# One block for router and experts, shared weights split once, shared tiles transposed from the token buffer

**Profiler page.** The page is one execution under the profiler, slowest core; times in us unless marked ns, Lnnn a source line. Parts: engine busy times, 40 slices in busy tenths (PEclk is TensorE's granted clock), DMA queues, the critical chain, the costliest instruction groups (busy, mean ns, idle before and its releaser), DMA issues. The chain is left out here.

```text
span 1028.1 us, 18791 instructions
## 1 busy us (share of the span) xinstructions
PE 932.0 (91%) x6447; PEld 855.4 (83%) x6447; DVE 719.9 (70%) x1315; ACT 520.2 (51%) x1013; POOL 226.7 (22%) x166
## 2 busy tenths in 40 slices
PE   4998699997859998999999999975899689999998
PEld 3887599996458998999999999962788567899988
DVE  3446699995359885887888878858588575656555
ACT  3343233332237665777777767623455353454543
POOL 6220132221005680034222332240122000000000
PEclk9998999999659998999999999977799899999999
DMA  8920000000067867577776777434000100000002
GB/s 305 271 94 1 1 1 1 1 1 1 4 223 267 278 227 291 207 227 239 234 217 204 226 239 230 84 64 130 1 1 1 62 22 21 22 21 21 20 1 82
DMA packets 54278, 116.70 MB, mean 114 GB/s; under 512 B 7668, under 2 KB 40150, under 8 KB 45910
## 3 DMA queue, kind: packets, MB, share of 16 engines
q1 hardware_dynamic: 43894, 103.73, 29.8%
q0 software_dynamic: 8160, 10.26, 5.2%
q10 hardware_dynamic: 2176, 2.10, 0.6%
HBM read 91.35 MB, written 22.62 MB: 111 GB/s over the span
## 5 line engine op out<-in xcount | busy, mean ns | idle before, releaser
L139 PE MATMUL e_ps_h<-e_xh,e_w1h 128*128 128x256 f32 x496 | 143.5, 289 | 2.5 <-DVE e_w1l L1653 2.5
L140 PE MATMUL e_ps_h<-e_xl,e_w1h 128*128 128x256 f32 x496 | 140.5, 283 | 0.0
L141 PE MATMUL e_ps_h<-e_xh,e_w1l 128*128 128x256 f32 x496 | 140.4, 283 | 0.0
L140 PE MATMUL e_ps_o<-e_w2l,e_hh 128*128 128x256 f32 x496 | 139.4, 281 | 0.0
L139 PE MATMUL e_ps_o<-e_w2h,e_hh 128*128 128x256 f32 x496 | 139.3, 281 | 0.0
L141 PE MATMUL e_ps_o<-e_w2h,e_hl 128*128 128x256 f32 x496 | 139.3, 281 | 0.0
L1669 POOL DMA_INDIRECT accumulated<-m_yo,m_token x46 | 84.2, 1831 | 217.2 <-ACT m_yo L1789 204.3
L1770 ACT ACTIVATE e_hf<-e_ps_h,e_b1s 128x256 f32<-128x256 f32 x248 | 103.7, 469 | 38.4 <-PE e_ps_h L141 35.9
L962 POOL TENSOR_TENSOR at_pr<-at_pr,at_inv 128x1168 f32<-128x1168 f32 (+2 forms) x48 | 58.6, 1234 | 229.8 <-DVE at_inv L909 229.8
L139 PEld LDWEIGHTS e_ps_h<-e_xh,e_w1h 128*128 128x128 f32 x496 | 95.6, 193 | 3.0 <-DVE e_w1l L1653 3.0
L140 PEld LDWEIGHTS e_ps_h<-e_xl,e_w1h 128*128 128x128 f32 x496 | 95.6, 193 | 0.0
(11 more groups left out here) (294 smaller groups left out, 2538.3 us busy)
## 6 DMA issues: line engine op xcount, KB each, us to landing
e_w1s<-in_m_w SPq DMA_DIRECT2D x31, 1024.0 KB, 4.9
e_w2s<-in_m_w SPq DMA_DIRECT2D x31, 1024.0 KB, 7.0
slots_in<-zero SPq DMA_DIRECT2D x23, 258.0 KB, 9.5
e_xin<-slots_in SPq DMA_DIRECT2D x23, 258.0 KB, 4.9
as_wk<-in_a_wk SPq DMA_DIRECT2D x2, 1024.0 KB, 9.6
as_wv<-in_a_wv SPq DMA_DIRECT2D x2, 1024.0 KB, 12.4
X<-in_x SPq DMA_DIRECT2D x1, 2048.0 KB, 21.0
accumulated<-zero SPq DMA_DIRECT2D x8, 256.0 KB, 6.5
```

Source lines behind the costliest of these rows:

```text
L139: nc.tensor.matmul(out, lh, rh, start=start, stop=False)
L140: nc.tensor.matmul(out, lh, rl, start=False, stop=False)
L141: return nc.tensor.matmul(out, ll, rh, start=False, stop=stop)
```

**Old kernel.**

| | us |
|---|---|
| median of 3 runs (lowest, highest) | 1031.82 (1018.0, 1035.13) |
| the profiled execution: its own time, its span | 1029.89, 1028.1 |
| busy in the span: TensorE, VectorE, ScalarE, GpSimd | 932.0, 719.9, 520.2, 226.7 |
| mean granted TensorE clock of the span | 0.947 |
| TensorE busy in 290 to 300 us, and the granted clock there | 1.97 of 10.00, 0.50 |
| TensorE busy in 320 to 380 us | 58.68 of 60.00 |
| TensorE busy in 380 to 400 us, and the granted clock there | 14.00 of 20.00, 0.83 |
| TensorE busy in 400 to 640 us | 240.00 of 240.00 |

**Computes.**

```python
logits = relu(xf @ Wr1 + br1) @ Wr2 + br2          # router, 8 experts
gates = softmax(logits)
tg, ti = top_k(gates, 2)
tg = softmax(tg / 2)
out = silu(xf @ Ws1 + bs1) @ Ws2 + bs2             # shared expert, all tokens, 256 -> 1024 -> 256
for e in range(8):
    h = silu(xf @ We1[e] + be1[e]) @ We2[e] + be2[e]
    out = out + sum(tg * (ti == e))[:, None] * h
```

**Patch.** The router loses its block and runs at the head of the experts' block; its results use the experts' PSUM. The router's second bias is added by VectorE over all logits instead of by one matmul for each row tile. Twelve of the 16 aggregations of the layer norm, and the table load for the square root, move into the last steps of the attention. The shared weights are loaded and split once, between the chunks of the router. Shared tiles are transposed by TensorE straight from `m.xn`, with no copy to `xin`, and TensorE's first nine steps are unrolled. TensorE counts the choices after the first layer of tile 0 and no longer ahead of it, and VectorE numbers them and computes the slots back to back. Routed tiles keep their work; their weights have a count of their own (`unit`).

```diff
+            if static and NT - 3 <= t < NT:
+                wait(dve, s_bn, t)
+                aggregate(4 * (t - NT + 3))
...
-        for t in range(NT):
-            nc.vector.bn_aggr(g.mv[:, t, :], g.stats[:, t, :]).then_inc(s_aggr, 1)
+        aggregate(12)
+        dve.wait_ge(s_aggr, NT)
...
+        nc.scalar.preload_act_table(ACT.Sqrt)
...
-                            nc.tensor.matmul(ps_l[:, c * CT + a, :], hid[:, c % 2, ts], r2[:], start=True, stop=False)
-                            last = nc.tensor.matmul(ps_l[:, c * CT + a, :], g.ones[0:1, :], rb2[:], start=False, stop=True)
...
+    def sync(self, sp):
+        w = self.w
+        for dst, src in ((self.r1[:], w["r1"]), (self.rb1[:], w["rb1"]), (self.r2[:], w["r2"]),
+                         (self.rb2[:, 0, :], w["rb2"].to_broadcast([P, E]))):
+            sp.dma_start(dst, src).then_inc(self.s_w, 16)
...
+                last = nc.tensor.matmul(self.ps_l[:, c * CT + a, :], self.hid[:, c % 2, a * P:(a + 1) * P], self.r2[:],
+                                        start=True, stop=True)
+            last.then_inc(self.s_lg, 1)
...
+        transpose(0)
+        transpose(1)
+        between(pe)
+        pe.wait_ge(self.s_w, 16 * 4)
...
+            between(dve, c)
+        dve.wait_ge(self.s_w, 16 * 4)
+        dve.wait_ge(self.s_lg, chunks)
+        link = self.chain.link
+        link(dve, v.tensor_tensor(self.lg[:], self.ps_l[:], self.rb2[:].to_broadcast([P, NT, E]), ALU.add))
+        link(dve, v.tensor_reduce(self.mx[:], self.lg[:], AX.X, ALU.max))
+        v.tensor_tensor(self.sh[:], self.lg[:], self.mx[:].to_broadcast([P, NT, E]), ALU.subtract).then_inc(self.s_sh, 1)
...
+        if is_shared(j, shared):
+            return slice(E, E + 1)
+        return bass.ds(eng.value_load(one(m.eid[0:1, :], j), min_val=0, max_val=NE - 1), 1)
...
+    def high_w1(act, u, q):
+        wait(act, s_w1d[q], arrived(u, q))
+        nc.scalar.copy(w1h[:, q, :], w1s[:, q, :]).then_inc(s_w1h, 1)
...
+        def step(j, q):
+            static = isinstance(j, int)
+            if not static or j < J:
+                e = expert(sp, j, False)
+                wait(sp, s_w1l, unit(j) - 1)
+                load_w1(e, unit(j), 1 - q)
+                wait(sp, s_xlo, j - 1)
+                if static and j == S:
+                    sp.wait_ge(m.s_sc, 16 * NT * TOPK)
+                rows = g.xs.rearrange("(j a p) d -> j p a d", p=P, a=ROWS)
+                rows = rows[j - S] if static else rows[bass.ds(j - S, 1)].rearrange("j p a d -> p (j a) d")
+                sp.dma_start(xin[:, q], rows).then_inc(s_xl[q], 16)
+            if not static or S < j <= J:
+                e = expert(sp, j - 1, False)
+                wait(sp, s_w2l, unit(j - 1) - 1)
+                load_w2(e, unit(j - 1), q)
...
+        router.sync(sp)
+        load_w1(slice(E, E + 1), 0, 0)
+        load_w2(slice(E, E + 1), 0, 0)
+        sp.dma_start(b1s[:], w["b1"].rearrange("e p m -> p e m")).then_inc(s_b1, 16)
...
+        steps(sp, step, S + 1, J + 1, (S + 3, J - 2))
...
+                    direct = static and j + 1 < S
+                    if direct:
+                        pe.wait_ge(router.s_xn, ROWS * (j + 2))
...
+                        wait(pe, s_xl[1 - q], rows_in(j + 1, 1 - q))
...
+                    common = is_shared(j, shared)
+                    wq = 0 if common else 1 - q
+                    wait(pe, s_w1l, 1 if common else unit(j) + 1)
+                    wait(pe, s_xlo, j + 1)
...
+        router.tensor(pe, lambda eng: make(True)(-1, 1))
         make(True)(0, 0)
...
+        router.count(pe, ps_c)
         make(True)(1, 1)
...
-        step(-1, 1)
-        router.count(pe, ps_c)
-        step(0, 0)
-        step(1, 1)
         pe.wait_ge(router.s_num, 1)
-        steps(pe, step, 2, J + 1)
+        for j in range(2, S + 1):
+            make(True)(j, j % 2)
+        steps(pe, make(False), S + 1, J + 1, (S + 1, J - 2))
...
-                    nc.scalar.copy(w1h[:, 1 - q, :], w1s[:, 1 - q, :]).then_inc(s_w1h, 1)
-                    wait(act, s_tr, j + 2)
-                    nc.scalar.copy(xh[:, 1 - q], ps_x[:, 1 - q]).then_inc(s_xh, 1)
+                    if not is_shared(j + 1, shared):
+                        if not static or j > S - 1:
+                            wait(act, s_m1, MP * j)
+                        high_w1(act, unit(j + 1), q)
+                    high_x(act, j + 1, 1 - q)
...
+        def between(eng, c):
+            if c == 1:
+                high_w1(eng, 0, 0)
+            if c == 2:
+                high_x(eng, 0, 0)
+
+        router.scalar(act, between)
+        nc.scalar.preload_act_table(L.func)
+        make(True)(0, 0)
+        nc.scalar.preload_act_table(ACT.Exp)
         router.gate(act)
         nc.scalar.preload_act_table(L.func)
-        steps(act, make(True), 0, 3, (3,))
+        make(True)(1, 1)
+        make(True)(2, 0)
         act.wait_ge(router.s_eid, 1)
-        steps(act, make(True), 3, S + 1, (3, S + 1))
...
-                if static and j == -1:
+                if static and j == 0:
                     router.number(dve, ps_c)
-                if static and j == 0:
                     router.slots(dve)
                 if not static or j + 1 < J:
-                    wait(dve, s_m2, j)
-                    wait(dve, s_w2d[1 - q], arrived(j + 1, 1 - q))
-                    nc.vector.tensor_copy(w2h[:, 1 - q, :], w2s[:, 1 - q, :]).then_inc(s_w2h, 1)
-                    low_w2(dve, j + 1, 1 - q)
+                    if not is_shared(j + 1, shared):
+                        if not static or j > S - 1:
+                            wait(dve, s_m2, j)
+                        high_w2(dve, unit(j + 1), q)
+                        low_w2(dve, unit(j + 1), q)
             return step

...
+        def between(eng, c):
+            if c == 1:
+                low_w1(eng, 0, 0)
+            if c == 2:
+                high_w2(eng, 0, 0)
+                low_x(eng, 0, 0)
+            if c == 3:
+                low_w2(eng, 0, 0)
+
+        router.vector(dve, between)
         router.choose(dve)
-        steps(dve, make(True), -1, S + 1, (3, S - 1))
+        steps(dve, make(True), 0, S + 1, (3, S - 1))
         steps(dve, make(False), S + 1, J + 1, (S + 3, J - 2))
...
-            router.logits()
...
```

More of the change, by code:

```diff
@@ L913, in step, with aggregate @@
                     nc.vector.tensor_tensor(pl[:, cs], probs_t[:, cs], ph[:, cs], ALU.subtract).then_inc(s_plo, 1)
+            if static and NT - 3 <= t < NT:
+                wait(dve, s_bn, t)
+                aggregate(4 * (t - NT + 3))
+        def aggregate(t0):
+            for t in range(t0, t0 + 4):
+                nc.vector.bn_aggr(g.mv[:, t, :], g.stats[:, t, :]).then_inc(s_aggr, 1)
         nc.vector.memset(pr[:, :, L.cols:], 0.0).then_inc(s_pad, 1)
@@ L1406, in __init__ @@
         self.s_k, self.s_eid = sem(T + "slots"), sem(T + "tile_experts")
[L1408 to L1414, removed]
-        with ExitStack() as ctx:
[L1416 to L1454, removed]
-                            nc.tensor.matmul(ps_l[:, c * CT + a, :], hid[:, c % 2, ts], r2[:], start=True, stop=False)
-                            last = nc.tensor.matmul(ps_l[:, c * CT + a, :], g.ones[0:1, :], rb2[:], start=False, stop=True)
[L1457 to L1511, removed]
@@ new lines, in __init__, with staging @@
+        self.s_w, self.s_xn, self.s_t = sem(T + "weights"), sem(T + "xn"), sem(T + "transposed")
+        self.s_xt = [sem(f"{T}x_copied{k}") for k in range(DK)]
+        self.s_r1, self.s_relu, self.s_lg = sem(T + "hidden"), sem(T + "relu"), sem(T + "logits")
+        self.s_sh, self.s_ids = sem(T + "shifted"), sem(T + "token_numbers")
+        self.sh = t8("sh")
+        self.deviation = InverseDeviation(nc, g, sem, T + "ln")
+    CT, RH = 4, D // 4
+    def staging(self, nc):
+        T, CT, RH = self.T, self.CT, self.RH
+        with ExitStack() as ctx:
+            sb = lambda name, shape: ctx.enter_context(nc.sbuf_tensor(T + name, shape, FP))
+            self.xt = sb("xt", [P, 2, DK, CT * P])
+            self.r1, self.rb1, self.r2, self.rb2 = sb("r1", [P, DK, RH]), sb("rb1", [RH, 1]), sb("r2", [RH, E]), sb("rb2", [P, 1, E])
+            self.hid, self.lg = sb("hid", [RH, 2, CT * P]), sb("biased_logits", [P, NT, E])
@@ new lines, in tensor, with transpose, second @@
+    def tensor(self, pe, between):
+        nc, g, m, CT = self.nc, self.g, self.m, self.CT
+        chunks = NT // CT
+        def transpose(c):
+            pe.wait_ge(self.s_xn, CT * (c + 1))
+            for k in range(DK):
+                wait(pe, self.s_xt[k], c - 1)
+            for k in range(DK):
+                for a in range(CT):
+                    last = nc.tensor.transpose(self.ps_x[:, c % 2, k, a * P:(a + 1) * P],
+                                               m.xn[:, c * CT + a, k * P:(k + 1) * P], g.ident[:])
+            last.then_inc(self.s_t, 1)
+        def second(c):
+            pe.wait_ge(self.s_relu, c + 1)
```

(177 more changed lines are left out.)

59 lines of the change are left out of this document (18 added, 41 removed).

**Predicted.** TensorE bounds the routed tiles, so the gain is their earlier start: 101 minus 85 is 16 us, plus 6 before the logits, 22 us off 1031.8; predicted 1010 us, 8 times in 10 between 998 and 1023.

**After the run.** The kernel now needs 3.6% less time.

The changed kernel takes 984.85 us, the median of 10 runs (980.5 to 993.62), against 1032.26 us of 10 runs before (1016.58 to 1036.34): 47.4 us less by the medians. Single executions of one kernel lie up to 23 us apart, so the ratio, 0.964 with a 95% interval of 0.9572 to 0.9709, is taken over the faster runs of each kernel (those within 1.5% of its fastest), whose means are 986.95 and 1023.79 us, 36.8 us apart. The profiled execution took 984.91 us with a span of 983.2 us, 44.9 us less than before.

The account below looks back on a forecast made before the run.

Parts of the forecast that it names:

- 16 us from there to the first routed tile: Shifted logits to first routed transposes: 101 us before, 85 us expected after, so 16 us gained.
- direction and place: Gain between first attention and first routed tile, 22 us; faster by over 2% 0.68, within 2% 0.27, slower 0.05.
- 1 to 2 us behind the shifted logits: First expert matmul, 13 us behind the logits before, would come 1 to 2 us behind them.
- the rows: Head of the shared tiles: TensorE's two waits for rows, 10.8 us, since rows now come straight from the token buffer.
- 6 to 7 us up to the logits: Router's second matmuls are the chain; bias matmuls leaving, statistics and a table load moved ahead gain 6 to 7 us.
- the 16 bias matmuls at their own time: Router: 16 pairs of about 0.31 us leave TensorE, so 5 us.
- some 83 us of work: Shared tiles on TensorE: some 83 us of work, ending about 84 us behind the logits.
- the scatter: 32 issues estimated 10 us shorter without VectorE's subtractions; slots about 20 us behind the logits instead of 29.
- two equal chains: Behind the logits, shared tiles end after about 84 us and routed rows arrive after 82 to 85 us, level.
- they run the same matmuls as before: Routed tiles, bounded by TensorE, keep their matmuls; the gain has to come from when the first one starts.

**Why the prediction was too cautious.**

**The main cause.** TensorE reached the first routed tile earlier: its transposes came at 355.92 us instead of 390.35, 34.4 of the 44.9 us between the spans. Behind that stand three parts of the change. The router's bias matmuls leave TensorE: when they alone return, 9.4 us come back up to the logits and 2.6 behind them. The shared weights are ready when the logits are: when their load alone is put behind the logits, the first routed transposes come 10.2 us later. VectorE no longer splits weights for every shared tile: when that work alone returns it is 11.2 us, and with the work shrunk to one column in the kernel before, 6.3 us go. These sizes are read inside traces. By device time none of the three runs on the changed kernel stands apart from the whole change: they took 0.9639, 0.9574 and 0.9669 of the kernel before against 0.964, each with an interval of about 0.01 to either side. What the times do show is the sum: with all three undone, and the bias buffers where they had been, the kernel took 1016.95 us, 0.9951 of the kernel before (0.9911 to 0.999), so these four hold nearly all of the gain.

The forecast had 6 us up to the logits, 16 us from there to the first routed tile and nothing behind it. The traces give 10.6, 23.8 and 10.5 us.

**Right: direction and place, but for half a reason.** The forecast, 1010 us, put most of the gain before the first routed tile, where it was. The first expert matmul was said to come 1 to 2 us behind the shifted logits, and came 0.82 behind. The reason given was the rows, for which TensorE had waited 10.8 us. With the rows direct but the weights loaded only behind the logits, that matmul came 9.46 us behind them: the early weights, which the forecast did not count, were needed too. Whether early weights alone would have done it was not tried.

**Wrong: 6 to 7 us up to the logits.** It was 10.6, of which 9.4 lie between the router's head and the logits; the other 1.2 us lie ahead of it, where executions differ by more. The sum took the 16 bias matmuls at their own time, 5 us, and 1 to 2 us for the early statistics and table load, and left out the clock. Before, the router ran at a mean granted clock of 0.74 although TensorE was busy for 28.27 of 28.30 us, and 512-column matmuls behind the bias matmuls took 3.26 us for the two of a chunk, 1.93 in the changed kernel. With the bias matmuls back alone, the mean granted clock was 0.74 again and the way from the router's head to the logits 9.4 us longer: they brought the lower of the two levels, 1.2 GHz, with them.

**Wrong: "some 83 us of work" in the shared tiles.** It was 76.2 us up to the first routed transposes. The 83 us had been read off the old trace from first matmul to the stop (81.7 us by its rows) and taken as work, though they held 2.5 us of waits for split weights and a start at half the clock, granted 0.50 from 301 to 307 us. With the bias matmuls back alone, where the shared tiles started at 0.50 too, they took 78.4 us. The Trainium skill ("TensorE: Matmul & The Clock Gate", "Loop structure matters more than you think") says that a long wait for DMA between matmuls sends them back to the low clock; the trace agrees behind the 6.0 us wait for slots, 1.00 up to 384 us and 0.50 from 390 to 396. At the head of the shared tiles such a wait is not the whole story: the clock had already fallen, to 0.67 on average, from 286 to 289 us, while TensorE was busy, and stayed at 0.50 through the gap.

**Half right: the scatter.** It was said to lose 10 us of 67.4 as VectorE's subtractions left; it lost 22.2. With the splits shrunk to one column in the old kernel, and all loads kept, it took 51.5 us, so the splitting work accounts for 15.9; most of the rest is the wait for pieces to land, 6.84 us down to 2.06, which went with the weight loads and the row copies (no run parts the two) and not with VectorE's work. This mis-sizing counted. The forecast took two equal chains, TensorE's tiles (84 us) and the scattered rows (82 to 85 us), so both had to be shorter for 77.0 us. In the changed kernel the load of the first routed rows was started 64.8 us behind the logits:

```profile
343.68 0.38 SPq L1739 DMA_DIRECT2D e_xin<-slots_in  x1
```

With 12.2 us more of scatter, as forecast, and the 4.8 us that such a load takes at the median, the rows would have come about 82 us behind the logits (an estimate), and TensorE would have waited for them. The Trainium skill ("SBUF — State Buffer", "Who interferes with whom") says that a VectorE instruction with two SBUF inputs contends with a GpSimd instruction that reads SBUF, but infers that descriptor generation is spared. The trace agrees with the first and not with the second: with VectorE's splitting put back in the changed kernel, single issues took up to 2.62 us beside 128 x 2048 subtractions of two SBUF operands and 0.97 us without, and the measurement decides.

**Wrong: "they run the same matmuls as before", so no gain in the routed tiles.** The instructions are the same and the stretch is still 6.9 us shorter. 4.1 us come from the order of two allocations: with the bias buffers moved behind the hidden values, and nothing else changed, the tile went from 11.54 back to 11.72 us. The other 2.8 us match the half clock behind the vanished wait for slots: with the splits shrunk in the old kernel, that wait went and the routed stretch fell from 260.95 to 258.2 us.

**Not settled.** 3.6 us behind the last routed transposes were not tried; in kernels that differ from the changed one only ahead of them that stretch took 371.5 to 374.9 us, so part of it can be spread. Nor were the direct transposes, the unrolled code and the early statistics by themselves; together they stand behind what is left when the four parts are undone, half a per cent of the time. The unrolled code did not make TensorE wait for instructions: its waits marked "issue" sum to 0.5 us between 250 and 400 us.

**What to carry to other kernels.**

When a stretch of the old trace is used as work in a sum, take out its waits and its low-clock part first. When a wait for one input goes, look what else was not ready by then: the weights held the first expert matmul as well as the rows. Price a removed instruction with the clock of its neighbours as well as its own time. Long VectorE subtractions from SBUF beside GpSimd's indirect DMAs cost those DMAs a quarter to 30% of their rate here (32 took 67.4 us against 51.5 in the old kernel and 63.4 against 45.2 in the new one), so work that can be done once should be done before they start.

**What was not expected of the hardware.**

The place of buffers in SBUF changed TensorE's rate here. With 9504 bytes in each partition of bias buffers ahead of the hidden values, a routed tile took 11.54 us in the changed kernel and in three kernels made from it; with them behind, 11.72 us, in the changed kernel as in the kernel before, at a granted clock of 1.00 in all. With nothing but that place changed, the spacing of matmuls moved from 113.7 to 118.3 ns in the second layer, whose stationary operand is the hidden values, and by 0.5 ns in the first. Why is open.

TensorE's clock fell to the lower level without a pause in its records. With the bias matmuls back, TensorE was busy 28.23 of the 28.40 us of the router's stretch; the granted clock was 1.00 from 272 to 284 us and 0.50 from 285.5 us to the end. What TensorE did from 280.8 to 283.3 us, before it fell, was matmuls of eight columns, half of them with one input row. In the changed kernel, without those of one row, it stayed at 1.00 from 266 us on.
